# Router logits of two routed layers: from split operands and a TensorE transpose to float32 operands in column tiles and a VectorE transpose

**Trace summary.** One profiled execution on the slowest core, in us unless ns is written; L12 is line 12 of the kernel. 1 busy time (PEld: TensorE's weight loads), 2 busy tenths in 40 slices (PEclk: granted clock), 3 DMA queues, 4 the chain that ended last, 5 costly groups with the idle time before them and its releaser, 6 DMA issues.

```text
span 1777.6 us, 27291 instructions
## 1 busy us (share of the span) xinstructions
PE 1679.0 (94%) x10784; PEld 1365.3 (77%) x10784; DVE 1191.9 (67%) x1790; ACT 634.2 (36%) x1080; POOL 805.6 (45%) x566
## 2 busy tenths in 40 slices
PE   6789999999999999999999999999987889889897
PEld 5578888888888888888888888888766778777675
DVE  4996767677676767677676767677676766575632
ACT  4224322333233332323233322323355655454521
POOL 6444453544444455445445444544424445435340
PEclk9899999999999999999999999999998999999989
DMA  5323232333323233323322332332223232322211
GB/s 181 86 75 100 81 107 85 95 106 100 94 86 108 78 95 114 97 88 93 103 83 89 119 98 82 100 102 79 84 78 105 66 94 74 102 87 92 88 45 48
DMA packets 77741, 163.94 MB, mean 92 GB/s; under 512 B 8880, under 2 KB 9136, under 8 KB 76720
## 3 DMA queue, kind: packets, MB, share of 16 engines
q1 hardware_dynamic: 77616, 162.21, 30.4%
HBM read 153.78 MB, written 8.39 MB: 91 GB/s over the span
## 4 chain that ended last, share of the span: by engine, by line
PE 80%; DVE 10%; issue 3%; POOL 2%; ACT 2%; DMA 2%; POOLq 0%; DVEq 0%; SPq 0%; ACTq 0%
PE ring L432 25%; PE ring L433 24%; PE ring L434 24%; PE att L506 2%; PE att L494 2%; PE ring L469 2%; POOL w_lo L1343 1%; DMA raw<-in_stream 1%; ACT sT L725 1%; PE att L570 1%; DVE sin_t L1014 1%; PE ring L581 1%; DVE sc L1109 1%; DVE sc L1091 1%; POOL act_lo L1343 1%
## 5 line engine op out<-in xcount | busy, mean ns | idle before, releaser
L1343 POOL TENSOR_TENSOR w_lo<-raw,w_hi 128x512 fp32r<-128x512 f32 (+1 forms) x472 | 692.3, 1475 | 736.6 <-ACT w_hi L725 733.1
L432 PE MATMUL ring<-act_hi,w_hi 128*128 128x512 f32 x1200 | 479.7, 400 | 25.2 <-POOL w_lo L1343 15.5
L433 PE MATMUL ring<-act_hi,w_lo 128*128 128x512 f32 x1200 | 472.4, 394 | 0.0
L434 PE MATMUL ring<-act_lo,w_hi 128*128 128x512 f32 x1200 | 471.7, 393 | 0.0
L725 ACT ACTIVATE w_hi<-raw 128x512 fp32r<-128x512 f32 (+1 forms) x472 | 313.9, 680 | 379.1 <-PE ring L434 260.9
L432 PEld LDWEIGHTS ring<-act_hi,w_hi 128*128 128x128 f32 x1200 | 228.6, 190 | 79.4 <-issue 15.9
L432 PE MATMUL ring<-o_hi,w_hi 128*128 128x512 f32 x704 | 281.8, 400 | 6.1 <-DVE o_lo L1068 6.0
L1057 DVE TENSOR_TENSOR roping<-ring,cos_t 128x512 f32<-128x512 f32 x160 | 109.8, 686 | 252.8 <-PE ring L434 252.4
L433 PE MATMUL ring<-o_hi,w_lo 128*128 128x512 f32 x704 | 276.1, 392 | 0.0
L434 PE MATMUL ring<-o_lo,w_hi 128*128 128x512 f32 x704 | 275.3, 391 | 0.0
L434 PEld LDWEIGHTS ring<-act_lo,w_hi 128*128 128x128 f32 x1200 | 227.9, 190 | 49.7
(11 more groups left out here) (98 smaller groups left out, 1700.5 us busy)
## 6 DMA issues: line engine op xcount, KB each, us to landing
raw<-in_stream SPq DMA_DIRECT2D x232, 320.0 KB, 2.9
raw<-in_stream SPq DMA_DIRECT2D x240, 256.0 KB, 2.6
raw<-in_xT SPq DMA_DIRECT2D x16, 256.0 KB, 2.9
y_T<-y_acc SPq DMA_DIRECT2D x4, 1024.0 KB, 4.9
raw<-y_T SPq DMA_DIRECT2D x16, 256.0 KB, 3.2
x<-in_xT SPq DMA_DIRECT2D x16, 256.0 KB, 3.6
out_T<-x SPq DMA_DIRECT2D x3, 1024.0 KB, 4.7
out_T<-x SPq DMA_DIRECT2D x4, 256.0 KB, 2.2
```

The lines of the kernel that those rows point to most:

```text
L432: nc.tensor.matmul(out, w[0], x[0], start=start, stop=False)
L433: nc.tensor.matmul(out, w[1], x[0], start=False, stop=False)
L434: return nc.tensor.matmul(out, w[0], x[1], start=False, stop=stop)
L1343: return nc.gpsimd.tensor_tensor(out, whole, f(hi), ALU.subtract)
```

**Timings so far.**

- time, median of 3: 1781.07 us
- profiled execution: 1779.5 us, span 1777.6 us
- TensorE matmul (PE) busy: 1679.0 us, 94%
- VectorE (DVE) busy: 1191.9 us, 67%
- ScalarE (ACT) busy: 634.2 us, 36%
- GpSimd (POOL) busy: 805.6 us, 45%
- granted TensorE clock, mean: 0.981 of full speed
- chain that ended last: PE 80%, DVE 10%, issue 3%, POOL 2%, ACT 2%, DMA 2%

**Task.**

```python
logits = x @ Wr.T                    # 8 experts; layer 0 adds 5.0 at the sequence's language id
topw, topi = top_k(logits, 2)        # softmax over the two -> gates
h = einsum('btd,erd->bter', x, A)    # down: 8 experts x rank 16
out = x @ W.T + 2.0 * einsum('bter,bte,eor->bto', h, gates, B)
# layer 1 (ffn): the same on layer 0's output, plus a bias; its result joins the residual
```

**Patch.** The router weights are no longer a fifth block of the streamed weight piece: they are loaded once (`router`, 128 x 2 x 4 x 32, experts padded from 8 to 32 columns) and stay whole. The logits of a tile of 128 tokens are computed into 32 partitions of the bank, the four tiles in four groups of 32 columns of the array, from float32 operands: layer 0 reads the residual `x1` itself, layer 1 adds the products of the high and the low part. VectorE transposes the first 128 elements of each row of the bank, in blocks of 32 x 32, into `lt` and goes on from there. The ScalarE copy to `lg`, the TensorE transposes and the ring's L entries go. The token order of the routing changes with the 32 x 32 blocks, so `turn_gates` writes its result in another order, and the language ids are laid out anew. The wait for the split low part of the residual moves from layer 0's logits to its down projection.

```diff
-    if name[0] in "R" or name in ("A0", "A1"):
+    if name in ("A0", "A1"):
         return "ra" + name[1]
-WIDTH = {"k": 5, "v": 5, "q": 5, "m": 5, "f": 5, "r": 5}
+WIDTH = {"k": 5, "v": 5, "q": 5, "m": 5, "f": 5}
...
+                    sp.dma_start(router[:, :, :, :].rearrange("p l a n -> p (l a n)"), routers).then_inc(ld_late, 16)
...
             def logits(layer, c):
                 name = f"R{layer}", c
                 out = opened(name)
                 if layer == 0:
-                    pe.wait_ge(a1_ok, (c + 1) * KC)
+                    for j in range(KC):
+                        taken((f"out{j}", c))
+                    x = [x1[c % 2]]
                 else:
                     for j in range(KC):
                         taken((f"m{j}", c))
-                x = hidden(layer)
+                    x = [f(act_hi[2]), f(act_lo[2])]
+                if c == 0 and layer == 0:
+                    pe.wait_ge(ld_late, 32)
                 for a in range(KC):
-                    ins = three(out[:, :], weights(name, KC * P + (a + 1) * E - P), (x[0][:, a, :], x[1][:, a, :]),
-                                a == 0, a == KC - 1)
+                    for part in x:
+                        for t in range(TILES):
+                            ins = nc.tensor.matmul(out[quarter(t), 0:P], router[:, layer, a, :], part[:, a, tile(t)],
+                                                   start=a == 0 and part is x[0], stop=a == KC - 1 and part is x[-1])
                 full(name, ins)

             def down(layer, c):
                 name = f"A{layer}", c
-                full(name, block_of(opened(name), name, hidden(layer)))
-
-            def turn_logits(layer, c):
-                taken((f"R{layer}", c))
-                turn((f"L{layer}", c), lambda t: lg[:, tile(t)])
+                out = opened(name)
+                if layer == 0:
+                    pe.wait_ge(a1_ok, (c + 1) * KC)
+                full(name, block_of(out, name, hidden(layer)))

             def turn_gates(layer, c):
                 pe.wait_ge(gate_ok, c * 2 + layer + 1)
-                turn((f"G{layer}", c), lambda t: gate_x[:, t, :, :].rearrange("p e r -> p (e r)"))
+                name = f"G{layer}", c
+                out = opened(name)[:, :].rearrange("p (a b t) -> p b a t", a=TILES, b=4)
+                for b in range(4):
+                    ins = nc.tensor.transpose(out[:, b, :, :], gate_x[:, b, :, :].rearrange("p e r -> p (e r)"), ident)
+                full(name, ins)
...
-            def logits_out(layer, c):
-                name = f"R{layer}", c
-                out = full(name)
-                if c == 0 and layer == 0:
-                    act.wait_ge(y_stored, 16 * CHUNKS)
-                else:
-                    full((f"L{1 - layer}", c - 1 + layer))
-                copy(lg[:, :], out[:, :]).then_inc(ring_free[USE[name][0]], 1)
...
-            def routed_logits(layer, c):
+            def routed_logits(layer, c, chain):
-                name = f"L{layer}", c
-                src = full(name)[:, :].rearrange("p (a n) -> p a n", a=TILES)[:, :, P - E:P]
+                name = f"R{layer}", c
+                turned = full(name)[:, 0:P].rearrange("p (b t) -> p b t", b=4)
+                free(name, nc.vector.transpose(lt[:, :, :], turned))
+                taken(name)
+                src = lt[:, :, 0:E]
                 if layer == 0:
-                    free(name, stt(out=rt["l"][:, :, :], in0=lang[:, c * TILES:(c + 1) * TILES, :], scalar=LANG_BIAS,
+                    chain.then(stt(out=rt["l"][:, :, :], in0=lang[:, c * TILES:(c + 1) * TILES, :], scalar=LANG_BIAS,
                                    in1=src, op0=ALU.mult, op1=ALU.add))
                 else:
-                    free(name, nc.vector.tensor_copy(rt["l"][:, :, :], src))
+                    chain.then(nc.vector.tensor_copy(rt["l"][:, :, :], src))
```

More of the change, by code:

```diff
@@ L82, in ring_order @@
             o += [[(f"out{j}", c - 1) for j in range(KC)],
-                  [("R0", c - 1), ("A0", c - 1), ("L0", c - 1)],
+                  [("R0", c - 1), ("A0", c - 1)],
                   [(f"m{j}", c - 1) for j in range(KC)],
-                  [("R1", c - 1), ("A1", c - 1), ("L1", c - 1)]][hb]
+                  [("R1", c - 1), ("A1", c - 1)]][hb]
         if c > 1 and hb == 1:
@@ L90, in ring_order @@
     o += [("f0", c - 1), ("f1", c - 1), ("G1", c - 1)] + [(f"out{j}", c) for j in range(KC)] + [("f2", c - 1)]
-    o += [("R0", c), ("A0", c), ("L0", c), ("f3", c - 1)]
+    o += [("R0", c), ("A0", c), ("f3", c - 1)]
     o += [("m0", c), ("m1", c), ("m2", c), ("G0", c), ("m3", c)]
-    o += [("R1", c), ("A1", c), ("L1", c), ("f0", c), ("f1", c), ("f2", c), ("G1", c), ("f3", c)]
+    o += [("R1", c), ("A1", c), ("f0", c), ("f1", c), ("f2", c), ("G1", c), ("f3", c)]
     return o
@@ L102, in content @@
         return f"{name}.{i % KC}"
-    if name in ("vT", "svT") or name[0] in "LG" or name[:2] == "pv":
+    if name in ("vT", "svT") or name[0] in "RG" or name[:2] == "pv":
         return None
@@ L129 @@
         continue
-    if _name[0] in ("b1", "b2", "b3", "A0", "A1"):
+    if _name[0] in ("b1", "b2", "b3"):
         FINAL[-1] = _name
@@ L217, in then, with build @@
         self.eng.wait_ge(self.sem, self.n)
-def build(nc, xT, pos, idx, idx_tile, mask, bias, consts, stream, outT, yT):
+def build(nc, xT, pos, idx, idx_tile, mask, bias, routers, consts, stream, outT, yT):
     with ExitStack() as ctx:
@@ L241, in build @@
         ffn_b = sb("ffn_b", [P, KC])
+        router = sb("router", [P, 2, KC, T])
+        lt = sb("lt", [P, 4, T])
         table_in = sb("table_in", [P, 1])
@@ L271, in build @@
             x1 = [sb(f"x1_{i}", [P, KC, CT], of=second) for i in range(2)]
-            lg = sb("lg", [P, CT], of=second)
             gate_x = sb("gate_x", [P, TILES, E, R], of=second)
@@ L288, in build @@
         hi_ok, lo_ok = sems("hi_ok lo_ok")
-        ld_const, ld_pos, ld_idx, ld_pos_rest, ld_idx_rest, ld_mask, ld_tile, ld_x1, y_stored, stored = sems(
-            "ld_const ld_pos ld_idx ld_pos_rest ld_idx_rest ld_mask ld_tile ld_x1 y_stored stored")
+        ld_const, ld_late, ld_pos, ld_idx, ld_pos_rest, ld_idx_rest, ld_mask, ld_tile, ld_x1, y_stored, stored = sems(
+            "ld_const ld_late ld_pos ld_idx ld_pos_rest ld_idx_rest ld_mask ld_tile ld_x1 y_stored stored")
         own_ok, table_chain, table_ok, trig_ok, masking, table_loaded = sems(
@@ L395, in _ @@
                     sp.dma_start(idx_ti[:, :], idx_tile).then_inc(ld_tile, 16)
-                    sp.dma_start(ffn_b[:, :], bias).then_inc(ld_const, 16)
+                    sp.dma_start(ffn_b[:, :], bias).then_inc(ld_late, 16)
+                    sp.dma_start(router[:, :, :, :].rearrange("p l a n -> p (l a n)"), routers).then_inc(ld_late, 16)
                 for c in range(CHUNKS - 1):
@@ L661, in unit @@
                     down(hb // 2, c - 1)
-                    turn_logits(hb // 2, c - 1)
                 if c and hb == 2:
@@ L697, in _ @@
             down(0, c)
-            turn_logits(0, c)
             base(1, 3, c - 1)
@@ L709, in _ @@
             down(1, c)
-            turn_logits(1, c)
             for j in range(3):
@@ L924, in unit @@
                 if c and hb in (1, 3):
-                    logits_out(hb // 2, c - 1)
                     down_out(hb // 2, c - 1)
@@ L975, in _ @@
             refill("f2", c - 1)
-            logits_out(0, c)
             down_out(0, c)
@@ L982, in _ @@
                 mid_out(j, c)
-            logits_out(1, c)
             down_out(1, c)
@@ L1187, in add_residual @@
                 free(name, tt(x1[c % 2][:, j, :], out[:, :], x1[c % 2][:, j, :], ALU.add))
-            def routed_logits(layer, c):
-                name = f"L{layer}", c
-                src = full(name)[:, :].rearrange("p (a n) -> p a n", a=TILES)[:, :, P - E:P]
+            def routed_logits(layer, c, chain):
[4 more added lines that the diff above has]
+                src = lt[:, :, 0:E]
                 if layer == 0:
-                    free(name, stt(out=rt["l"][:, :, :], in0=lang[:, c * TILES:(c + 1) * TILES, :], scalar=LANG_BIAS,
+                    chain.then(stt(out=rt["l"][:, :, :], in0=lang[:, c * TILES:(c + 1) * TILES, :], scalar=LANG_BIAS,
                                    in1=src, op0=ALU.mult, op1=ALU.add))
                 else:
-                    free(name, nc.vector.tensor_copy(rt["l"][:, :, :], src))
+                    chain.then(nc.vector.tensor_copy(rt["l"][:, :, :], src))
             def routed(layer, c, chain):
-                taken((f"L{layer}", c))
                 def wide(ap):
@@ L1282, in unit @@
                 if c and hb in (1, 3):
-                    routed_logits(hb // 2, c - 1)
+                    routed_logits(hb // 2, c - 1, chain)
                 if c > 1 and hb == 1:
@@ L1313, in _ @@
             chain = Chain(dve, routing)
-            dve.wait_ge(ld_const, 32)
+            dve.wait_ge(ld_late, 32)
```

(18 more changed lines are left out.)

**Outcome.** Faster: a run takes 1.1% less time than it did.

The changed kernel takes 1760.49 us (median of 4 runs, 1760.26 to 1763.3) beside 1781.38 us for the kernel before: ratio 0.9887, 95% interval 0.987 to 0.9904. Run a second time, it took 1761.63 us (1759.67 to 1764.24) beside 1777.4 us: 0.9907, 0.9892 to 0.9921. The profiled execution took 1760.3 us.

A forecast was written before the change was run, and what follows sets the result against it. TensorE was taken to bound the kernel, busy 94% of the span. 13.1 us of its own time plus 3 us for less waiting made 16 us in all: 1765 us, range 1760 to 1770.

The forecast's parts named there:

- TensorE's own time: Logits and turn, eight passes: 2.14 us saved per layer-0 pass, 1.13 us per layer-1 pass, 13.1 us in all.
- Overlap, the condition of it all: Slow case: 32-column logit matmuls do not overlap; layer 0 takes 2.9 us, layer 1 5.8 us, kernel near 1791 us; slower 0.03.
- The earlier routing: VectorE's routing starts after the logits, about 2.1 us earlier; with the last chunk's dropped operand wait, 3 us added.
- the second limit: Routing loop: TensorE turns logits, VectorE picks experts, ScalarE's exponential precedes emptying the next scores; TensorE stood 3.23 us.

**Why the prediction was right.**

The forecast was 1765 us, 16 us less, in a range of 1760 to 1770; the two takes, each beside its own runs of the kernel before, gave 21 and 16 us less, and the first, 1760.49 us, lies just inside the range.

**TensorE's own time: right, a little too large.** The forecast took 1.78 us off each layer-0 pass of the logits, 0.77 us off each layer-1 pass and 0.36 us off each turn, 13.1 us in eight passes. Cut at the same instructions, the profiled executions of the kernel before and of the changed kernel differ by 19.2 us, and the stretches that hold seven of the passes became shorter by 2.0, 2.0, 2.0, 2.6 us (layer 0, the last with a 0.44 us wait that went) and 1.1, 1.1, 1.3 us (layer 1): 12.2 us, and 10.4 us in a second profile of the changed kernel. The size came from the scores of the first attention, which have the same shape: sixteen float32 matmuls of 32 columns held TensorE 1.01 us there and 1.02 us here. A layer-1 pass took 1.89 us, not the 2.02 forecast. The eighth pass, in the last unit of the second attention, saved nothing: TensorE waits there for VectorE, 5.80 us for the transpose that frees the bank, where before it had waited 2.71 us for the logits' copy and 1.96 us for the bank.

**Overlap, the condition of it all: shown.** The forecast named as its strongest danger that the 32-column matmuls would not overlap. With the same matmuls ordered so that neighbours write the same column group, a layer-0 pass took 2.39 us and a layer-1 pass 5.88 us, and the kernel took 1780.33 us, 1.0002 of the kernel before. This is the main cause of the gain: four column groups at work at once, with records that start 6 to 7 ns apart instead of 109 ns, make the logits 2.3 and 3.1 times cheaper than one group at a time, and without that nothing is gained. The forecast had priced this case at 1791 us: too dear, in part because where the tile changes two groups still overlap, so that a layer-0 pass took 2.39 us and not 2.9, and because two waits in chunk 0 became shorter by 4 us together. The Trainium skill, "TensorE: Matmul & The Clock Gate", Part 3: Packing small matmuls, gives 2.38 times for three column tiles; this trace agrees in kind, with 2.3 and 3.1 for four.

**The earlier routing: right in kind, its size in part luck.** The forecast had VectorE start its routing about 2.1 us earlier, since it had been idle 2.47 us before it, and put 3 us for less waiting, a figure that it did not work out. In the first unit with a routing the exponential came 2.24 us earlier, counted from the scores of the unit before (17.19 us after them, before 19.43); TensorE's own work there became shorter by 2.02 us, so its wait for the score copies went only from 3.23 to 2.99 us. Over five units the stretch with that wait shrank by 3.07 us, 2.83 of them in the two layer-1 units, as the forecast had it, and 2.37 in one of these, chunk 1's. There VectorE had been idle longest, 3.19 us, and the exponential now came before GpSimd's next split, which in the other four units, and in all five of the kernel before, holds up the routing:

```profile
1567.08 0.20 ACT L885 ACTIVATE rs_e<-rs_d 128x4 f32<-128x4 f32 x1
1567.26 1.27 POOL L1342 TENSOR_TENSOR w_lo<-raw,w_hi 128x512 fp32r<-128x512 f32 x1 [2.79 <-ACT w_hi L735]
1569.78 1.17 PE L572 MATMUL att<-q_f,k_f 32*128 32x128 f32 x32 [0.83 <-ACT sT L735]
```

With the down projection ahead of the logits, and TensorE's work the same, 5 to 9 us came back: three waits grew by 3.8 us, and the stretches between the units took 2 to 3 us more, part of it at a lower granted clock (0.90 against 0.95 in the first). With the old turn put back 8 to 12 us came back: TensorE's turning is some 4 us of it, and the 3.07 us of the waits returned in full. So it matters that the logits stand first and that no other engine lies between them and VectorE.

**Which engine is the link: wrong.** The forecast saw the second limit in a loop that ends on ScalarE, which takes one exponential and only then empties the next scores. With that exponential moved behind the copies, on the kernel with the down projection first, the wait for the scores fell from 3.85 to 0.85 us, but 2.96 us stood one step later, for VectorE's copies behind the routing, and the kernel took 0.9944 of the kernel before, against 0.9936 with the down projection first alone. The limit there is VectorE's own row: softmax, routing, copies out of the ring. After the change it has no idle time ahead of the routing in any of the six units; before it had 2.47, 2.51, 1.63, 3.19 and 1.64 us in five of them. That the same move would do nothing for the changed kernel itself was not tested. TensorE's waits for this row also make extra TensorE time partly free in chunk 0: with the old wide logits back, 10.7 us more of TensorE work, the five stretches with the wait became shorter by 3.8 us, and the kernel's median rose by 5 to 8.5 us.

**What is left.** Of the 19.2 us between the two profiled executions 12.2 and 3.07 are accounted for; 3.9 lie in stretches that hold none of the seven passes and none of the waits for the score copies behind them. Of these, 1.5 us arose before the first scores of the second attention, where the program is the same but for the loads at its start; that point lay between 1266.0 and 1268.3 us in all kernels run here. And 1.55 us are the clock after one wait. These are the matmuls behind the last gates, on TensorE, in the kernel before and then after the change:

```profile
1766.81 0.69 PE L432 MATMUL ring<-h_hi,w_hi 128*128 128x512 f32 x1 [2.78 <-POOL h_lo L1343]
1767.30 0.63 PE L433 MATMUL ring<-h_hi,w_lo 128*128 128x512 f32 x1
1767.72 0.63 PE L434 MATMUL ring<-h_lo,w_hi 128*128 128x512 f32 x1
```

```profile
1749.16 0.50 PE L434 MATMUL ring<-h_hi,w_hi 128*128 128x512 f32 x1 [2.78 <-POOL h_lo L1342]
1749.50 0.39 PE L435 MATMUL ring<-h_hi,w_lo 128*128 128x512 f32 x1
1749.73 0.40 PE L436 MATMUL ring<-h_lo,w_hi 128*128 128x512 f32 x1
```

The same wait of 2.78 us, and behind it the matmuls start 0.43 us apart before and 0.23 us after; the granted clock of the seven microseconds around it was 0.76 and 1.00 of 2.4 GHz. In the changed kernel's second profile the same wait, 2.79 us, was followed by 0.43 us again. So this piece is no gain of the change. The last unit, 1.47 us longer after the change at a granted clock of 0.75 against 0.81, was only 0.24 us longer in the second profile, at 0.87. The 2.06 us saved between the units came again, as 2.9 us; what made them stays open.

**What to carry to other kernels.**

A product with few output columns is worth giving to column groups, one tile of tokens each, if the loop over tiles is the innermost: the order alone was worth 17 to 20 us here. A result that another engine needs for a long serial chain should come before the big matmuls that do not depend on it, and go to that engine without a stop. Before a wait is blamed on the engine that ends it, look what stands behind that engine's next instruction: moving one link of the chain only moved the wait by one step.

**What the runs showed of the hardware that was not expected.**

VectorE instructions of 0.19 us with two operands in SBUF took 0.93 us (changed kernel, 1402.21) and 1.19 us (with the down projection first, 1402.15); both started while GpSimd ran a split of 1.27 us, and ended 0.05 us after that split's end (1403.14 against 1403.08, and 1403.34 against 1403.29). A reduction of one SBUF operand that ran inside the first of these splits (1401.98) kept its 0.19 us. The Trainium skill, "SBUF — State Buffer", SBUF: two separate sides, says that a VectorE instruction with two SBUF inputs and a GpSimd instruction share a port pair as an exclusive lock, which the one that starts first holds for its whole instruction; these rows agree. A split that falls into the routing ahead of its exponential cost VectorE's row 0.7 to 1.3 us in these units, before the change as after it. Where it falls depends on the schedule: in chunk 1's layer 1 after the change it started 0.18 us behind the exponential's start, and the wait for the scores was 0.83 us; with the old wide logits it came behind it in chunk 0's layer 0 too, and the wait was 0.84 us.
